# Attention with a feed-forward block on one core: transposes of a pair two slots behind its scores, value products in even slots, and a new timetable

**Profiler page.** How to read it: one execution, slowest core, us unless ns; L and a number is a source line. 1 busy time by engine, 2 the same in 40 slices (tenths; PEclk the granted TensorE clock), 3 DMA queues, 4 the chain that set the end, 5 groups by cost and what they waited for, 6 DMA issues and landing times.

```text
span 431.9 us, 11215 instructions
## 1 busy us (share of the span) xinstructions
PE 392.9 (91%) x3500; PEld 351.0 (81%) x3500; DVE 305.2 (71%) x1052; ACT 287.2 (66%) x873; POOL 333.4 (77%) x401
## 2 busy tenths in 40 slices
PE   5686987979999999999899999999999999798995
PEld 5675876959789987989799987998798979677985
DVE  2578996666876788577876788487866786556554
ACT  3385797667784878477875878478856795467122
POOL 4269737688996899769987899779976999578243
PEclk9578998989999999999999999999999999969999
DMA  6482331000000100010100110010000010000000
GB/s 209 172 307 99 105 117 29 25 2 2 27 3 11 41 27 0 0 49 0 27 0 12 36 27 0 0 49 27 0 0 24 0 27 2 26 0 26 2 25 26
DMA packets 13036, 16.86 MB, mean 39 GB/s; under 512 B 2384, under 2 KB 11344, under 8 KB 12880
## 3 DMA queue, kind: packets, MB, share of 16 engines
q1 hardware_dynamic: 12432, 15.78, 11.2%
q10 hardware_dynamic: 576, 0.73, 0.5%
HBM read 14.41 MB, written 2.10 MB: 38 GB/s over the span
## 4 chain that ended last, share of the span: by engine, by line
PE 58%; POOL 16%; DVE 12%; issue 9%; ACT 2%; DMA 2%; DVEq 0%; POOLq 0%; SPq 0%; ACTq 0%
PE G_ps L1120 12%; PE G_ps L1122 10%; PE G_ps L1121 10%; PE O_ps L1251 8%; PE S_ps L1217 8%; PE T_ps L1232 7%; POOL score L528 5%; POOL score L489 4%; POOL y_l L519 3%; DVE score L943 2%; DMA scratch<-in_wq 2%; DVE pT L967 2%; POOL x_rs L493 1%; DVE o_l L973 1%; DVE x_st L916 1%
## 5 line engine op out<-in xcount | busy, mean ns | idle before, releaser
L657 ACT ACTIVATE score<-score,neg_max 128x129 f32<-128x129 f32 (+1 forms) x256 | 113.4, 446 | 18.1 <-DVE neg_max L943 17.1
L489 POOL TENSOR_TENSOR score<-maskrow,bias 128x386 f32<-128x386 f32 x128 | 120.6, 963 | 3.6 <-PE T_ps L1232 1.9
L528 POOL TENSOR_SCALAR score<-score,rdenom 128x128 f32<-128x128 f32 x112 | 91.6, 828 | 22.1 <-DVE rdenom L951 21.6
L943 DVE CUSTOM_DVE_ANT_0 score<-S_ps,score 128x129 f32<-128x129 f32 (+1 forms) x256 | 76.3, 353 | 39.8 <-PE S_ps L1217 21.0
L666 ACT ACTIVATE score<-score,rdenom 128x128 f32<-128x128 f32 (+1 forms) x128 | 51.1, 448 | 35.1 <-DVE rdenom L951 35.1
L1232 PE MATMUL T_ps<-ident,score 128*128 128x128 f32 x384 | 55.3, 282 | 17.6 <-POOL score L528 13.2
L1232 PEld LDWEIGHTS T_ps<-ident,score 128*128 128x128 f32 x384 | 43.8, 144 | 22.5 <-issue 21.4
L1251 PE MATMUL O_ps<-pT,v_live 128*64 128x256 f32 (+1 forms) x512 | 52.0, 348 | 0.0
L657 ACT ACTIVATION_READ_ACCUMULATOR score<-score,neg_max 128x1 f32 x256 | 48.2, 188 | 0.0
L1217 PE MATMUL S_ps<-k_h,q_h 64*128 64x130 f32 (+1 forms) x256 | 43.4, 335 | 5.2 <-DVE neg_max L943 3.0
L1251 PEld LDWEIGHTS O_ps<-pT,v_live 128*64 128x64 f32 x512 | 33.5, 144 | 16.2 <-issue 6.5
(11 more groups left out here) (113 smaller groups left out, 1147.0 us busy)
## 6 DMA issues: line engine op xcount, KB each, us to landing
xs<-in_x SPq DMA_DIRECT2D x8, 256.0 KB, 3.0
scratch<-in_q SPq DMA_DIRECT2D x4, 512.0 KB, 3.5
scratch<-in_s SPq DMA_DIRECT2D x4, 512.0 KB, 4.8
scratch<-in_x SPq DMA_DIRECT2D x8, 256.0 KB, 2.7
out_rows<-out_sb SPq DMA_DIRECT2D x16, 128.0 KB, 1.7
bias<-in_bias_rows SPq DMA_DIRECT2D x1, 1544.0 KB, 7.5
scratch<-in_wo SPq DMA_DIRECT2D x2, 512.0 KB, 3.6
bias<-in_bias_rows SPq DMA_DIRECT2D x1, 772.0 KB, 10.6
```

The lines of the kernel that those rows point to most:

```text
L489: g.tensor_tensor(score[:, h % RING, :], maskrow[:, :], bias[:, h, :], ALU.subtract).then_inc(score_bias, 1)
L528: i = g.tensor_scalar(score[:, s, c:c + w], score[:, s, c:c + w], rdenom[:, s, qt:qt + 1], None, ALU.mult)
L657: a.activation(score[:, s, c:c + w], score[:, s, c:c + w], ACT.Exp, bias=neg_max[:, s, qt:qt + 1], scale=-1.0, accum_out=denom[:, s, qt:qt ...
L943: v.tensor_tensor_reduce(out=score[:, s, c:c + w], in0=S_ps[i][:, s0:s0 + w], in1=score[:, s, c:c + w], scale=1.0, scalar=3.0e38, op0=ALU. ...
```

**Starting point.**

- time before, median of 3 (range): 431.85 us (431.21 to 433.22)
- profiled execution: time, span: 433.66 us, 431.9 us
- granted TensorE clock, mean of the span: 0.964
- TensorE busy, matmuls: 392.9 us, 91%
- GpSimd busy: 333.4 us, 77%
- VectorE busy: 305.2 us, 71%
- ScalarE busy: 287.2 us, 66%
- TensorE in the chain that ended last: 58%

**Task.**

```python
# per batch: x 256x256, 16 heads of 64, one k and v head for all of them, F = 1024
xn = layernorm(x, g_in)
q = (xn @ Wq).reshape(b, n, H, DH).transpose(0, 2, 1, 3) * scale
k, v = split(xn @ Wkv); k, v = concat([null_k, k]), concat([null_v, v])
sim = einsum('bhid,bjd->bhij', q, k) + concat([null_col, attn_bias])
sim = where(causal_mask, neg, sim); sim = where(mask_p, sim, neg)
attn = softmax(sim)
a = layernorm(einsum('bhij,bjd->bhid', attn, v).reshape(b, n, INNER) @ Wo, g_out)
# feed-forward, weights dequantised as (q - 128) * scale
h = layernorm(a) * gamma + beta
y = silu(h @ w1 + b1)
out = x + a + 0.5 * (y @ w2 + b2)
```

**Change tried.** The transposes of a pair, and the copies out of PSUM, move from one slot behind its scores to two. The value products of a couple of pairs move from odd to even slots. Reciprocals and the scaling of both heads move from the pair's own slot to the next one: VectorE takes the reciprocals ahead of its `shift`, ScalarE scales ahead of the exponentials, GpSimd directly behind the bias rows. The timetable is written anew, so the matmuls of each slot change (slot by slot, in matmuls of W, Q, F1, F2, KV: before 24, 12, 24, 60, 12, 24, 24, and KV with 12; after 24, 24, 12, 36, 24, 36, 24, and KV with 12). VectorE scales the odd heads in all of batch 0 as before. The last batches get timetables of their own, and one batch more is unrolled ahead of the loop.

```diff
 STEADY = [
-    (0, "A", "F1", 2, 2, 0), (0, "B", "Q", 3, 0, 1), (1, "A", "F1", 3, 2, 2), (1, "B", "X", 0, -1, 0),
-    (2, "A", "W", 0, 1, 1), (3, "A", "Q", 0, -1, 2), (3, "A", "W", 1, 1, 0), (3, "B", "F2", 0, 2, 1),
-    (4, "B", "Q", 1, -1, 2), (5, "A", "F2", 1, 2, 0), (5, "A", "HT", 0, 1, 1), (6, "A", "F1", 0, 1, 2),
-    (6, "B", "Q", 2, -1, 0), (7, "A", "KV", 0, -1, 1), (7, "A", "F1", 1, 1, 2)]
+    (0, "A", "F1", 1, 2, 0), (0, "B", "Q", 3, 0, 1), (1, "A", "F1", 2, 2, 2), (1, "B", "F1", 3, 2, 0),
+    (1, "B", "X", 0, -1, 1), (2, "B", "Q", 0, -1, 2), (3, "A", "W", 0, 1, 0), (3, "B", "Q", 1, -1, 1),
+    (4, "A", "W", 1, 1, 2), (5, "A", "F2", 0, 2, 1), (5, "B", "Q", 2, -1, 0), (6, "A", "F2", 1, 2, 2),
+    (6, "B", "HT", 0, 1, 1), (7, "A", "KV", 0, -1, 0), (7, "B", "F1", 0, 1, 2)]
...
     B - 1: [
-            (0, "A", "F1", 2, 2, 0), (0, "B", "Q", 3, 0, 1), (1, "A", "F1", 3, 2, 2), (2, "A", "W", 0, 1, 1),
-            (2, "B", "W", 1, 1, 0), (3, "A", "F2", 0, 2, 2), (3, "B", "F2", 1, 2, 1), (5, "A", "HT", 0, 1, 0),
-            (6, "A", "F1", 0, 1, 2), (6, "A", "F1", 1, 1, 1), (7, "A", "F1", 2, 1, 0), (7, "B", "F1", 3, 1, 2)],
+            (0, "A", "F1", 1, 2, 0), (0, "B", "Q", 3, 0, 1), (1, "A", "F1", 2, 2, 2), (1, "B", "F1", 3, 2, 0),
+            (3, "A", "W", 0, 1, 1), (3, "B", "W", 1, 1, 2), (4, "A", "F2", 0, 2, 0), (5, "A", "F2", 1, 2, 1),
+            (6, "A", "HT", 0, 1, 0), (6, "B", "F1", 0, 1, 2), (7, "A", "F1", 1, 1, 1), (7, "B", "F1", 2, 1, 0)],
-    B: [(2, "A", "W", 0, 1, 1), (3, "A", "W", 1, 1, 2), (3, "B", "F2", 0, 2, 0), (4, "B", "F2", 1, 2, 1),
-        (5, "A", "HT", 0, 1, 0), (PAIRS, "A", "F1", 0, 1, 2), (PAIRS, "A", "F1", 1, 1, 1),
+    B: [(0, "A", "F1", 3, 2, 2), (3, "A", "W", 0, 1, 0), (3, "A", "F2", 0, 2, 1), (3, "B", "W", 1, 1, 2),
+        (6, "A", "F2", 1, 2, 1), (7, "A", "HT", 0, 1, 0), (PAIRS, "A", "F1", 0, 1, 2), (PAIRS, "A", "F1", 1, 1, 1),
...
             batch(1)
-            with eng.Fori(2, B - 1) as b:
+            batch(2)
+            with eng.Fori(3, B - 1) as b:
...
# GpSimd, slot p, behind the bias rows of the next pair
+                    if pair_runs(b, p - 1) and not odd_on_vector(b, p - 1):
+                        normalise_odd(b, p - 1)
...
-                    if attends(b) and not (isinstance(b, int) and b == 0):
-                        normalise_odd(b, p)
...
# ScalarE
-                    if p % 2 == 0 and pair_runs(b, p - 3) and inside(b, 0, B - 1):
+                    if p % 2 == 1 and pair_runs(b, p - 4):
                         o_high(b, p // 2 - 2)
...
+                    if pair_runs(b, p - 1):
+                        normalise_even(b, p - 1)
                     if attends(b):
                         exponentials(b, p)
...
-                    if pair_runs(b, p - 1):
-                        even_transposed(b, p - 1)
-                    if attends(b):
-                        normalise_even(b, p)
+                    if pair_runs(b, p - 2):
+                        even_transposed(b, p - 2)
...
# VectorE
+                    if pair_runs(b, p - 1):
+                        denominators(b, p - 1)
...
                     if attends(b):
                         shift(b, p)
-
-                    if p % 2 == 0 and pair_runs(b, p - 3) and inside(b, 0, B - 1):
+                    if odd_on_vector(b, p - 1):
+                        normalise_odd(b, p - 1)
+
+                    if p % 2 == 1 and pair_runs(b, p - 4):
                         o_low(b, p // 2 - 2)
...
-                    if pair_runs(b, p - 1):
-                        odd_transposed(b, p - 1)
-                    if attends(b):
-                        denominators(b, p)
-                        if isinstance(b, int) and b == 0:
-                            normalise_odd(b, p)
+                    if pair_runs(b, p - 2):
+                        odd_transposed(b, p - 2)
...
# TensorE
-                    if isinstance(b, int) and b == B and p == 0:
-
-
-                        job("F2", 0, B - 2, bank_of("F2", 0, B), B, range(FM - 4))
-                    if isinstance(b, int) and b == B and p == 5:
+                    if isinstance(b, int) and b == B and p == 7:
                         warm_up(STAY_WARM[0])
                     for n in jobs_a(b, p):
                         job(*n, b, rest(n, b))
-                    if pair_runs(b, p - 1):
-                        transposes(b, p - 1)
+                    if pair_runs(b, p - 2):
+                        transposes(b, p - 2)
                     for n in jobs_b(b, p):
                         job(*n, b, rest(n, b))
-                    if p % 2 == 1 and pair_runs(b, p - 2):
-                        values(b, p // 2 - 1)
-                    if isinstance(b, int) and b == B and p == 0:
-                        job("F2", 0, B - 2, bank_of("F2", 0, B), B, range(FM - 4, FM - 2))
+                    if p % 2 == 0 and pair_runs(b, p - 3):
+                        values(b, p // 2 - 2)
+                    if isinstance(b, int) and b == B and p == 1:
+                        job("F2", 0, B - 2, bank_of("F2", 0, B), B, range(FM - 2))
```

More of the change, by code:

```diff
@@ L67 @@
         (5, "B", "Q", 2, -1, 0), (6, "B", "KV", 0, -1, 1)],
-    B - 1: [(0, "A", "F1", 2, 2, 0), (0, "B", "Q", 3, 0, 1), (1, "A", "F1", 3, 2, 2), (2, "A", "W", 0, 1, 1),
-            (2, "B", "W", 1, 1, 0), (3, "A", "F2", 0, 2, 2), (3, "B", "F2", 1, 2, 1), (5, "A", "HT", 0, 1, 0),
-            (6, "A", "F1", 0, 1, 2), (6, "A", "F1", 1, 1, 1), (7, "A", "F1", 2, 1, 0), (7, "B", "F1", 3, 1, 2)],
-    B: [(2, "A", "W", 0, 1, 1), (3, "A", "W", 1, 1, 2), (3, "B", "F2", 0, 2, 0), (4, "B", "F2", 1, 2, 1),
-        (5, "A", "HT", 0, 1, 0), (PAIRS, "A", "F1", 0, 1, 2), (PAIRS, "A", "F1", 1, 1, 1),
+    B - 1: [(0, "A", "F1", 1, 2, 0), (0, "B", "Q", 3, 0, 1), (1, "A", "F1", 2, 2, 2), (1, "B", "F1", 3, 2, 0),
+            (3, "A", "W", 0, 1, 1), (3, "B", "W", 1, 1, 2), (4, "A", "F2", 0, 2, 0), (5, "A", "F2", 1, 2, 1),
+            (6, "A", "HT", 0, 1, 0), (6, "B", "F1", 0, 1, 2), (7, "A", "F1", 1, 1, 1), (7, "B", "F1", 2, 1, 0)],
+    B: [(0, "A", "F1", 3, 2, 2), (3, "A", "W", 0, 1, 0), (3, "A", "F2", 0, 2, 1), (3, "B", "W", 1, 1, 2),
+        (6, "A", "F2", 1, 2, 1), (7, "A", "HT", 0, 1, 0), (PAIRS, "A", "F1", 0, 1, 2), (PAIRS, "A", "F1", 1, 1, 1),
         (PAIRS, "A", "F1", 2, 1, 0), (PAIRS, "A", "F1", 3, 1, 2), (PAIRS, "A", "F2", 0, 1, 1),
@@ L304, in attends, with odd_on_vector @@
             return inside(b, 0, B - 1)
-        def steps(b):
-            return range(2, PAIRS) if isinstance(b, int) and b == B else range(PAIRS)
+        def odd_on_vector(b, p):
+            return isinstance(b, int) and 0 <= PAIRS * b + p < PAIRS
         def pair_runs(b, p):
@@ L505, in base_rows @@
                     pool.wait_ge(xres_in, 16 * b)
[L506 to L510, removed]
+                if not (isinstance(b, int) and b < 2):
+                    pool.wait_ge(out_ready, TT * (b - 2) + t + 1)
+                else:
+                    pool.wait_ge(b2_half, 1)
                 g.tensor_tensor(base[:, t, :], xres[:, t, :], b2_row[:, :], ALU.add).then_inc(base_x, 1)
@@ L566, in batch @@
                     if inside(b, 1, B):
-                        if p == 2:
+                        if p == 3:
                             pool.wait_ge(a_vare, TT * (b - 1) + 1)
                             power(a_rs[:, 0:1], a_var[:, 0:1], 1).then_inc(a_rstd, 1)
-                        if p == 3:
+                        if p == 4:
                             h_rows(b, 0)
@@ L573, in batch @@
                             power(a_rs[:, 1:2], a_var[:, 1:2], 1).then_inc(a_rstd, 1)
-                        if p == 4:
+                        if p == 5:
                             h_rows(b, 1)
@@ L581, in batch @@
                             base_rows(b, p - PAIRS + TT)
-                    for kind, j, c, _ in jobs_b(b, p - 1):
-                        if kind == "F1":
-                            y_low(j, c)
-                    if attends(b) and not (isinstance(b, int) and b == 0):
-                        normalise_odd(b, p)
-                    for kind, j, c, _ in jobs_a(b, p):
+                    for kind, j, c, _ in jobs_b(b, p - 1) + jobs_a(b, p):
                         if kind == "F1":
@@ L736, in batch @@
                     return
-                if isinstance(b, int) and b == B:
-                    last_pairs()
-                for p in steps(b):
+                for p in range(PAIRS):
                     late, early = jobs_b(b, p - 1), jobs_a(b, p)
-                    if p % 2 == 0 and pair_runs(b, p - 3) and inside(b, 0, B - 1):
+                    if p % 2 == 1 and pair_runs(b, p - 4):
                         o_high(b, p // 2 - 2)
@@ L770, in batch @@
                     last_feed_forward()
[L772 to L778, removed]
             def last_feed_forward():
@@ L1037, in batch @@
                         x_norm(b)
-                    if p == 2 and attends(b):
```

(9 more changed lines are left out.)

**Forecast.** The prediction took TensorE as the bound, busy 43.44 of 45 us in a steady stretch. It took 8 us (about 6 steady, 2 in the start, none in the tail) from 431.85, giving 424 us, range 417.5 to 430.5.

**After the run.** The edit cost 11.4% of the run time.

The changed kernel takes 482.1 us (478.87 to 483.19, 4 runs) against 432.2 us: ratio 1.114, 95% interval 1.108 to 1.120. The prediction was 424 us, faster.

What follows compares the result with a forecast made beforehand.

Steps and rivals of the forecast that it cites:

- The sum: Whole kernel: of 21.4 us of TensorE's waits, about 6 saved in the steady part, 2 in the start, none in the tail.
- the 21.4 us of waits: TensorE waiting: 13.2 us for GpSimd's odd-head scaling, 3.7 for VectorE's in batch 0, 4.5 at the transposes of h.
- The even timetable stops engines from falling behind: All slots: without 60 matmuls beside 12, GpSimd and VectorE no longer fall behind, then idle; no size of its own.
- At most 1.56 us in 45 can be won: Steady part: TensorE busy 43.44 of 45 us, so at most 1.56 us to gain, 9.4 over 270 us.
- 45/8 = 5.6 us a slot: Steady part: a slot lasts about 5.6 us, the longest wait 2.4 us, so one more slot covers each wait.
- The tail was put down as unchanged: Tail: no gain; last transposes still behind GpSimd's 1.48 us of scaling, the last pair's chain as long as before.
- The start was to win 2 us: Start: about 2 us saved where TensorE idles 7.4 us of 35, partly behind weights and busy engines.
- The rival that the prediction named: Score ring: 8 buffers held a slot longer delay bias rows, shift and scores; 435 us with later tail; slower 0.1.

**Why the prediction was wrong.**

**The main cause.** The changed kernel is slower (482.1 against 432.2 us, ratio 1.114 with interval 1.108 to 1.120) because its new timetable puts the first query job one slot behind the transposes of x, with nothing between them on TensorE but the scores and six small transposes, 2.5 us in all. The result of the transposes has to go through a copy on ScalarE and a split on VectorE first, each behind older work in its engine's order, and that takes 5.2 us. In the six batches from the first scores of batch 1 to those of the last batch TensorE waited for it 1.1, 2.4 and then four times 2.9 us. In the fourth of these batches the next 12 matmuls ran at a granted clock of 0.53 and took 2.7 instead of 1.6 us, with the value products behind them at 0.76. With that one entry of the timetable moved back a slot, and all else of the change left in, the kernel took 457.1 us; the six batches fell from 310.3 to 288.9 us, against 283.0 before the change. And the kernel before, with the transposes of x moved so that only scores stood ahead of the query job, took 456.0 us: its six batches went from 283.0 to 308.2 us by a like wait (2.4 us) and a like fall of the clock (0.76, then 0.68). Half of the 50 us hang on this one distance.

**The sum had no term for waits that the change makes.** The step that failed was: of the 21.4 us of waits in the trace before, the extra slot takes away 8, and, without a word, no new wait comes. The first half held: TensorE's waits for GpSimd's scaling fell from 13.2 to 6.1 us, those for VectorE's scaling in batch 0 from 3.7 to nothing, those of the transposes of h from 4.5 to 3.7, together 11.6 us less. But the sum went only through the waits that stood in the old trace, and a new order makes new ones: 15.1 us for the split of xT, 8.0 us for a PSUM bank that the transposes of x now share with the query job of the slot before (1.6 us before), 5.1 us in the tail for copies of pT, and one of 3.8 us for the split of k. Nor had it a term for the slower clock behind them: with 20 dummy transposes ahead of the query job's wait, and no other engine quicker, the changed kernel took 474.6 us, 7.5 us less.

**"The even timetable stops engines from falling behind" looked at the wrong thing.** The prediction counted matmuls by slot (one slot with 60 beside one with 12, against 12 to 36 now) and took the evener load for the better. What a slot's load hides is the distance between a job and the job that reads its result. In the old order 6.9 us of work stood between the transposes of x and the query job, among it an output projection (24 matmuls, 3.0 us) and value products (1.5 us), and covered a way through ScalarE and VectorE of 5.0 us. In the new one both come behind the query job. The thin slot was exactly the one that had to cover the round trip.

**"At most 1.56 us in 45 can be won" held, and it should have set the odds.** A kernel whose TensorE is busy 43.44 of 45 us has nearly nothing to win there and much to lose. In the changed kernel it is busy 40.25 of 45 us. With the query job moved back a slot a steady batch (mean of four, scores to scores) takes 48.7 us, still not the 47.2 of before. In one such batch the second slot of lag left 0.7 us of TensorE's waits for GpSimd's scaling where there had been 1.6; but the transposes of x waited 1.1 us for their bank and the query job still 0.6 us for its input, 2.4 us of waits in place of 1.6. The prediction also took the 45 us of the stretch for the length of a batch (45/8 = 5.6 us a slot); a batch before takes 47.2 us and a slot 5.9, which changes nothing in its sum.

**The tail was put down as unchanged and grew from 85.9 to 98.0 us**, counted from the first scores of the last batch. The prediction looked only at the last pair's chain. The last batch has the same fault with the transposes of h: the F1 job right behind them waited 2.0 us for their split, and the next 4.9 us ran at a clock of 0.50. With that job and its followers a slot later, besides the query job's move, the tail took 88.4 us and the kernel 452.4 us (457.1 with the query job moved alone; the two intervals overlap, so the trace shows this gain and the time does not settle it).

**The start was to win 2 us and lost 8.6 us**, counted to the first scores of batch 1. The scores waited 4.4 us for the split of q in batch 0 and 3.8 us for that of k ahead of batch 1. With VectorE's scaling of the odd head back behind its splits the wait for k was 1.7 us and the start 68.6 us, where four other kernels with the new order had 71.0 to 72.7; but the time, 455.4 against 457.1 us without this step, with overlapping intervals, settles nothing. The product of beta and w1, 32 short matmuls in batch 0, took 7.0 us at a granted clock of 0.50 where it had taken 3.8 at 1.00; no run mended that, and the rest of the start's loss was not tried.

**The rival that the prediction named was not the one that came.** It was that the ring of score buffers runs short: bias rows late, `shift` late. Its first link did come: GpSimd waited 15.9 us for transposes before it could write bias rows, against 1.9, nearly all of it in batch 0. The second did not. VectorE's wait for bias rows was 18.7 us before in the stretch from 90 to 380 us; after, it is 2.3 us there and 3.6 in the whole trace. The ring was not the limit, although it was held longer.

**What stays open.** With the query job and the tail mended the kernel is still 5% slower than before. By the traces that is about 9 us in the start, 6 in the six batches and 2.5 in the tail. A timetable that frees the bank ahead of the transposes of x was not tried. Nor was the lag of two slots with the old timetable; that the lag costs nothing by itself is argued from the waits it removed, not shown.

**What to carry to other kernels.**

When a schedule is written anew, go through every pair of a producer and its reader and ask what the reading engine has to do in between, and behind what older work each hop on the other engines stands. Count that in microseconds, against the whole way through the other engines (here 3.9 us from the end of the transposes of x to the start of ScalarE's copy, and 1.3 us more to the end of VectorE's split; TensorE had 6.9 us of other work to cover it before the change and 2.5 after). The load of a slot and the waits of the old trace do not tell it. On a TensorE that is nearly always busy, add the slower clock behind a wait to its price: in one batch of the changed kernel 2.9 us of waiting cost about 4.5: 1.1 us more for the 12 matmuls of the query job and 0.5 us more for the value products behind them.

**What the runs showed of the hardware.**

- The clock fell behind short waits. After 2.89 us without work the granted clock was 0.53 over the next 2.68 us; in the old kernel with the transposes of x moved a slot later, after 2.43 us, it was 0.76 and then 0.68. In the changed kernel with the transposes of x ahead of the fourth F1 job, waits of 0.6 to 1.1 us were followed by the lower clock in three batches of six and by full clock in the others. So the same waits cost different amounts from batch to batch.
- Work for its own sake brought it back: with 20 dummy transposes in the place of the wait, the first of them at 0.52, the query job and the value products behind them ran at 1.00, 7.5 us less in the whole kernel.
- In the changed kernel ScalarE's copy of xT, whose input had been ready since 236.5 us, started at 240.40, behind a tanh whose own input came at 239.83. The Trainium skill ("TensorE: Matmul & The Clock Gate", Part 1, on the queues of the engines) calls ScalarE's and VectorE's order strictly first in, first out, and this trace agrees.
